# Layer 3's correlation and sum of shifts in 64x64 tiles, its output projection with 64 rows

## The diff under test

The stationary blocks of corr and of out3 are split in four, and only the two blocks of 64x64 on the diagonal (r = 0, 1) are used, since the others are zero. The two halves N of the tokens go to the two halves of the PSUM partitions, so the four products (r, N) of a shift use four different quarters of the array. What ScalarE copies is therefore laid out as (half of the tokens, head) x (half of the heads, 512 tokens), and the one write of it to DRAM becomes six. The output projection has 64 rows for each product, with Wo in another order, twice, in the load of ffn3's weights.

```diff
# packs
-CORR_PACK = ATTN_PACK
+CORR_PACK = dict(wq=KT * D, wk=KT * D, wv=KT * D, bq=2, bk=2, bv=D, bo=D)
-FFN3_PACK = dict(gate=KT * E3, we=KT * E3 * D, be=D)
+FFN3_PACK = dict(gate=KT * E3, we=KT * E3 * D, be=D, wo=2 * KT * D)
+HALF = P // 2
+        def half(i):
+            return slice(i * HALF, (i + 1) * HALF)
# TensorE, corr
-                    for N in range(2):
-                        for u in range(U):
-                            ins = mm(bank(2 * g + N), kst(b, g)[:, u, :], qx[:, g, 16 * u + N * 512:16 * u + N * 512 + 512],
-                                     start=u == 0, stop=u == U - 1)
+                    for u in range(U):
+                        for N in range(2):
+                            for r in range(2):
+                                h = half(r)
+                                ins = mm(psum[half(N), 2 * g + r, :], kst(b, g)[h, u, h], qx[h, g, 16 * u + N * 512:16 * u + N * 512 + 512],
+                                         start=u == 0, stop=u == U - 1, skip_group_check=True)
                     ins.then_inc(co_c, 1)
# TensorE, out3
-                    for N in range(2):
-                        for u in range(U):
+                    for u in range(U):
+                        for N in range(2):
                             at = SP_ - 16 * u + N * 512
-                            ins = mm(bank(2 * g + N), vst(b, g)[:, u, :], roll(2 * b + g)[:, at:at + 512],
-                                     start=u == 0, stop=u == U - 1)
-                        ins.then_inc(o3_o, 1)
+                            for r in range(2):
+                                h = half(r)
+                                ins = mm(psum[half(N), 2 * g + r, :], vst(b, g)[h, u, h], roll(2 * b + g)[h, at:at + 512],
+                                         start=u == 0, stop=u == U - 1, skip_group_check=True)
+                    ins.then_inc(o3_o, 1)
...
-                for i in range(8):
+                eng.wait_ge(ld_f3, 16)
+                for i in range(TI):
                     if i >= 2:
-                        eng.wait_ge(o3_x, 8 * b + i - 1)
-                    for g in range(2):
-                        ins = mm(psum[:, 4 + i % 2, 0:D], ot3[:, g, i * P:(i + 1) * P], w("wo", KT, wattn, CC)[:, g, :],
-                                 start=g == 0, stop=g == 1)
+                        eng.wait_ge(o3_x, TI * b + i - 1)
+                    for a in range(4):
+                        g, r = a // 2, a % 2
+                        for N in range(2):
+                            ins = mm(psum[:, 2 * (i % 2) + N, 0:D], ot3[half(N), g, r * 512 + i * P:r * 512 + (i + 1) * P],
+                                     w3("wo", 4)[half(N), a, :], start=a == 0, stop=a == 3)
                     ins.then_inc(o3_y, 1)
# ScalarE, corr
-                    eng.wait_ge(co_wr, 32 * b)
...
                     eng.wait_ge(co_c, 2 * b + g + 1)
+                    if b and g == 0:
+                        eng.wait_ge(co_wr, 16 * 12 * b)
                     act(c1[g][:, 0:T], psum[:, 2 * g:2 * g + 2, :].rearrange("p a n -> p (a n)"), ACT.Copy).then_inc(co_s, 1)
-                    act(c1[g][:, T:T + 16], psum[:, 2 * g, 0:16], ACT.Copy).then_inc(co_s, 1)
# ScalarE, out3
-                    for N in range(2):
-                        eng.wait_ge(o3_o, 4 * b + 2 * g + N + 1)
-                        act(ot3[:, g, N * 512:(N + 1) * 512], bank(2 * g + N), ACT.Copy).then_inc(o3_s, 1)
+                    eng.wait_ge(o3_o, 2 * b + g + 1)
+                    for r in range(2):
+                        act(ot3[:, g, r * 512:(r + 1) * 512], bank(2 * g + r), ACT.Copy).then_inc(o3_s, 1)
# VectorE, out3
-                for i in range(8):
-                    eng.wait_ge(o3_y, 8 * b + i + 1)
-                    add_x(2 * b, i, psum[:, 4 + i % 2, 0:D]).then_inc(o3_x, 1)
+                for i in range(TI):
+                    eng.wait_ge(o3_y, TI * b + i + 1)
+                    for N in range(2):
+                        ins = add_x(2 * b, TI * N + i, psum[:, 2 * (i % 2) + N, 0:D])
+                    ins.then_inc(o3_x, 1)
# SyncE, corr
-                        eng.wait_ge(co_s, 4 * layer + 2 * g + 2)
-                        eng.dma_start(scr1[a], c1[g]).then_inc(co_wr, 16)
+                        eng.wait_ge(co_s, 2 * layer + g + 1)
+                        for r in range(2):
+                            for N in range(2):
+                                eng.dma_start(scr1[a, half(r), N * 512:(N + 1) * 512], c1[g][half(N), r * 512:(r + 1) * 512])\
+                                    .then_inc(co_wr, 16)
+                            eng.dma_start(scr1[a, half(r), T:T + 16], c1[g][half(0), r * 512:r * 512 + 16]).then_inc(co_wr, 16)
                     for g in range(2):
                         a = 2 * layer + g
-                        eng.wait_ge(co_wr, 16 * 2 * (layer + 1))
+                        eng.wait_ge(co_wr, 16 * 12 * (layer + 1))
```

More of the change, by code:

```diff
@@ L1524, in add_bias @@
                         for t in tiles:
-                            ins = eng.tensor_tensor(x_sb[:, t, :], x_sb[:, t, :], wattn[:, AC["bo"]], ALU.add)
+                            ins = eng.tensor_tensor(x_sb[:, t, :], x_sb[:, t, :], wattn[:, (AC if kind == "attn" else CC)["bo"]], ALU.add)
                         ins.then_inc(signal, 1)
@@ L1740 @@
     arrays["attn2"] = attention(l2["Wq"], l2["Wk"], l2["Wv"], l2["Wo"], zero, zero, zero, zero)
-    arrays["corr"] = packed(CORR_PACK, wq=by_rows(l3["Wq"]), wk=by_rows(l3["Wk"]), wv=by_rows(l3["Wv"]), wo=by_rows(l3["Wo"]),
+    arrays["corr"] = packed(CORR_PACK, wq=by_rows(l3["Wq"]), wk=by_rows(l3["Wk"]), wv=by_rows(l3["Wv"]),
                             bq=per_feature(l3["bq"]), bk=per_feature(l3["bk"]), bv=on_all(l3["bv"]), bo=on_all(l3["bo"]))
@@ L1754 @@
     arrays["ffn2"] = packed(FFN2_PACK, gate=by_rows(f2["gate_weight"].T), gu=by_rows(gu.reshape(-1, D).T), down=down)
-    arrays["ffn3"] = packed(FFN3_PACK, gate=by_rows(f3["Wg"]), we=by_rows(f3["We"].transpose(1, 0, 2).reshape(D, -1)), be=f3["be"])
+    wo = l3["Wo"].reshape(4, HALF, D).transpose(1, 0, 2)
+    arrays["ffn3"] = packed(FFN3_PACK, wo=np.concatenate([wo, wo]), gate=by_rows(f3["Wg"]), we=by_rows(f3["We"].transpose(1, 0, 2).reshape(D, -1)), be=f3["be"])
     arrays["const"], arrays["rope"] = constants()
```

## What the kernel has to compute

```python
Q = (query @ Wq + bq)...; K = (key @ Wk + bk)...; V = (value @ Wv + bv)...   # 16 heads of 16; K, V padded from 154 to 1024 tokens
corr = irfft(rfft(Q) * conj(rfft(K)), n=1024)       # circular correlation over tokens
w, idx = top_k(corr.mean(axis=-1), 6)               # 6 shifts for each head
w = softmax(w)
rolled = V at tokens (t + idx) % 1024
out = sum over k of w[k] * rolled[k]
x = x + out @ Wo + bo
```

## The kernel as it stood

| | before |
|---|---|
| median of 3 runs (lowest to highest) | 2032.16 us (2027.49 to 2035.72) |
| the profiled execution, its span | 2025.4 us |
| TensorE busy (matmuls) | 1400.9 us, 69% |
| VectorE busy | 1255.7 us, 62% |
| ScalarE busy | 415.0 us, 20% |
| mean granted TensorE clock, whole span | 0.822 |
| granted clock, 1699 to 1786 us of the span | 1.00 |
| granted clock, 1786 to 1837 us | 0.98 |
| TensorE busy, 1837 to 1882 us | 44.65 of 45 us |

### Profiler output for the unedited kernel

How to read it: one execution, slowest core, us unless ns; L and a number is a source line. 1 busy time by engine, 2 the same in 40 slices (tenths; PEclk the granted TensorE clock), 3 DMA queues, 4 the chain that set the end, 5 groups by cost and what they waited for, 6 DMA issues and landing times.

```text
span 2025.4 us, 16984 instructions
## 1 busy us (share of the span) xinstructions
PE 1400.9 (69%) x5070; PEld 728.6 (36%) x5070; DVE 1255.7 (62%) x4181; ACT 415.0 (20%) x711; POOL 533.8 (26%) x560
## 2 busy tenths in 40 slices
PE   4566689976736556465627657837737788898998
PEld 2233346543312323222313233323414354344544
DVE  3445533433858878886887888878877244321675
ACT  1323341113113122131204203212210411100110
POOL 1000000000057246254426745753740000011000
PEclk8777789988958867786857877867877899999999
DMA  6433300250198468558686996996863102120000
GB/s 137 116 37 53 52 26 1 29 92 12 31 188 185 90 147 193 102 140 194 133 192 174 193 166 154 191 187 120 195 138 52 44 0 68 34 66 27 11 11 21
DMA packets 101196, 202.63 MB, mean 100 GB/s; under 512 B 27568, under 2 KB 65328, under 8 KB 99952
## 3 DMA queue, kind: packets, MB, share of 16 engines
q0 software_dynamic: 40960, 134.25, 29.8%
q1 hardware_dynamic: 60144, 67.30, 17.9%
HBM read 185.58 MB, written 15.73 MB: 99 GB/s over the span
## 4 chain that ended last, share of the span: by engine, by line
PE 39%; DVE 26%; DMA 17%; POOL 7%; issue 5%; ACT 3%; SPq 1%; ACTq 0%; DVEq 0%
DMA bufB<-scr_queries 8%; POOL ring L1539 7%; DVE m L1199 5%; PE psum L693 4%; DMA ring<-in_table,rowid 3%; PE psum L752 3%; DVE x_sb L1048 3%; PE psum L597 3%; PE psum L763 3%; DMA scr_queries<-bufB 2%; PE psum L523 2%; DVE ring L1043 2%; PE psum L634 2%; PE psum L606 2%; PE psum L663 2%
## 5 line engine op out<-in xcount | busy, mean ns | idle before, releaser
L1539 POOL DMA_INDIRECT ring<-in_table,rowid x512 | 508.9, 994 | 764.5 <-DVE prob L1332 329.7
L495 PE MATMUL psum<-bufB 112*128 112x154 bf16 x768 | 109.5, 316 | 224.9 <-DMA bufB<-scr_queries 184.2
L1048 DVE SCALAR_TENSOR_TENSOR x_sb<-ring,ew,x_sb 128x256 f32<-128x256 f32 x512 | 246.5, 481 | 5.0
L1043 DVE CUSTOM_DVE_ANT_0 ring<-xg,ring 128x256 f32<-128x256 f32 x512 | 212.8, 416 | 13.8 <-DMA ring<-in_table,rowid 13.8
L495 PEld LDWEIGHTS psum<-bufB 112*128 112x128 bf16 x768 | 78.6, 132 | 257.3 <-issue 191.0
L1525 POOL TENSOR_TENSOR x_sb<-x_sb,wattn 128x256 f32<-128x256 f32 x32 | 22.0, 721 | 539.8 <-ACTq L276 286.9
L1199 DVE TENSOR_REDUCE m<-psum 128x6 f32<-128x924 f32 x96 | 103.0, 1115 | 86.9 <-PE psum L495 82.0
L663 PE MATMUL psum<-xt,wf 128*128 128x512 f32 x320 | 148.4, 619 | 10.2 <-DVE bufA L1354 9.0
L1127 DVE TENSOR_TENSOR x_sb<-x_sb,psum 128x256 f32<-128x256 f32 x128 | 50.3, 418 | 125.4 <-PE psum L606 45.6
L817 ACT ACTIVATE thalf<-dots 128x4 f32<-128x4 f32 x128 | 26.2, 205 | 452.8 <-DVE dots L1043 452.1
L693 PE MATMUL psum<-wf,xt 128*128 128x512 f32 x256 | 114.3, 603 | 1.1 <-DVE x_sb L1425 1.0
(11 more groups left out here) (225 smaller groups left out, 2252.8 us busy)
## 6 DMA issues: line engine op xcount, KB each, us to landing
bufB<-scr_queries SPq DMA_DIRECT2D x84, 256.0 KB, 10.0
scr_queries<-bufB SPq DMA_DIRECT2D x12, 768.0 KB, 3.7
ring<-in_table,rowid POOLq DMA_INDIRECT x512, 5.8
wf<-in_ffn SPq DMA_DIRECT2D x1, 3848.0 KB, 21.9
wattn<-in_attn SPq DMA_DIRECT2D x3, 1282.0 KB, 7.6
bufB<-scr_keys SPq DMA_DIRECT2D x42, 80.0 KB, 5.2
ring<-in_ffn SPq DMA_DIRECT2D x1, 2696.5 KB, 22.2
bufA<-scr_roll SPq DMA_DIRECT2D x4, 592.0 KB
```

What stands on the lines that cost most here:

```text
L495: ins = mm(psum[:, pair + z, at:at + S], queries[0:MROW, h, i * P:(i + 1) * P], keys(b)[0:MROW, h, 0:S], start=True, stop=True)
L1043: return eng.tensor_tensor_reduce(row, xg[c % 3][:, i, :], row, 1.0, 0.0, ALU.mult, ALU.add, dots[:, g % 4, j:j + 1])
L1048: return stt(x, ring[:, GRP * (g % (RING // GRP)) + j, D:2 * D], ew[:, g % 4, j:j + 1], x, ALU.mult, ALU.add)
L1539: eng.indirect_dma_start(ring[:, s * GRP + j, :], None, io["table"], bass.IndirectOffsetOnAxis(ap=rowid[c % 3][:, at + j:at + j + 1], axis ...
```

## Forecast, written ahead of the run

TensorE was taken to bound the stretch the change touches, through three blocks of 80 full-array matmuls. Terms 17.3 - 2.5 + 9 + 18 - 1 = 41 us saved, partly lost if small weight loads show; forecast 1991 us, range 1978 to 2022.

## On the chip

The kernel now needs 1.5% less time.

| | before | after |
|---|---|---|
| median of the runs | 2031.09 us (4 runs, 2027.49 to 2035.72) | 1999.43 us (4 runs, 1990.54 to 2002.61) |
| ratio | | 0.9847, 95% interval 0.9822 to 0.9872 |
| the profiled execution, its span | 2025.4 us | 1988.4 us |
| TensorE busy | 1400.9 us, 69% | 1348.7 us, 68% |
| mean granted TensorE clock | 0.822 | 0.806 |

The account below looks back on a forecast made before the run.

Parts of the forecast that it names:

- the forecast's first step: Corr and out3 blocks: 160 quarter-tile instructions, four side by side, replace 80 full ones; a block takes 17.3 us, or 21.
- The way forecast for the slower side: Tiles differing in rows don't overlap: blocks keep 35 us, last projection adds 7, DMAs 5, 2044 us; slower chance 0.08.
- First correlation: 17.3 us off, 2.5 back for the DMAs: First correlation: 17.3 us saved, all on the chain; six DMAs per group at about 0.6 us each cost 2.5 us.
- Second correlation: only 9 us of 17.3 count: Second correlation: another 17.3 us off, but roll reads, twelve writes and the skewed read leave 9 us saved.
- the step that priced it: Ahead of top of batch 1: roll reads issued at 1771, then twelve writes, about 7 us, and skewed read, about 9.
- the 1795 it went on with: Start of top of batch 1, forecast at about 1795 us in place of 1804.00.
- the forecast's 1783: Out3 of batch 0, which needs roll: 29.8 us behind top of batch 0 gives 1781, now 1783.
- the forecast's frame: Forecast times set in the old kernel's frame, where the second correlation's end moves to 1768.
- Last out3: 36.85 us becomes 18.5: Last out3 block: 36.85 us becomes about 18.5, so 18 us saved.
- the longer copy and addition: A longer copy and addition at the ends, forecast to cost 1 us.

## Review

### Why the prediction was nearly right, and where it missed

**The main cause.** The time fell from 2031.1 to 1999.4 us because TensorE's array work in layer 3 halved. Only the diagonal quarters of the stationary blocks hold anything, and four 64x64 tiles run side by side, so a correlation takes 17.4 us in place of 34.6. With all 128 rows put back, everything else as changed, the blocks took 34.6 us again and the kernel 2039.1 us against 2027.7 before: the halved array work is the whole gain. That four quarters overlap was the forecast's first step, argued from tiles of 128x32 in other layers; it held to 0.1 us. The way forecast for the slower side, row halves that don't overlap, didn't come: the projection too, now 64 instructions of 64 rows, took 7.18 us against 7.17. This agrees with the Trainium skill, "TensorEngine Tiling (Array Packing)", section Key Properties, by which different tiles can load weights and multiply in parallel.

"The stretch" below is the time from the first correlation to ffn3, 183.7 us before and 146.4 after, each in one execution. "Top" is the choice of the best shifts; on TensorE it is eight instructions, which wait for the correlation to come back from DRAM (the skewed read). "Roll" is the shifted rows of weights that out3 multiplies; they are read from DRAM too.

**First correlation: 17.3 us off, 2.5 back for the DMAs.** Forecast 14.8, measured 15.2: the block gave 17.2, and the trip through DRAM behind it took 2.0 us longer. That the number of DMAs costs it, as forecast, isn't shown: with three writes for a group in place of six the time from the first correlation to top was 32.9 us, with six 33.0.

**Second correlation: only 9 us of 17.3 count.** Measured 8.5. The reason for the discount was right in kind: transfers, not TensorE, release what follows. With half of the second correlation's products left out, 8.6 us of work, top of batch 1 came only 0.9 us sooner behind its start and the whole stretch was 2.1 us shorter. But the step that priced it was wrong, and the number was luck. The forecast counted 7 us for SyncE to issue twelve writes and 9 us for the skewed read, from the issue of the reads of roll at 1771: that gives 1787, not the 1795 it went on with, and the landing of the writes isn't in it. (Nor does the first group of out3, ahead of top, reach so far: from the forecast's 1783 it would end at 1792.) After the change the same way took 24.5 us: 8.8 until the last write was issued, 6.2 until it had landed, 9.5 for the skewed read and its issue; that it ends at 1795 in the forecast's frame is because the term left out is about as large as the gap in the sum. The issuing didn't count at all. With half as many DMAs of the same bytes SyncE was done 3.2 us earlier, but the skewed reads were still issued 14.9 us behind the reads of roll, and the stretch stayed (146.5 against 146.4 us). The writes waited behind the reads of roll, issued just ahead of them: put first, they landed in 3.2 us in place of 7.3, and top of batch 1 came 2.2 us sooner. The Trainium skill, "DMA: Bandwidth & Descriptors", section "Queues, rings and completion order", says that a DMA engine takes the descriptors of one ring in order; the two landing times agree.

**Last out3: 36.85 us becomes 18.5.** It became 19.9, and with the end behind it 16.1 us were saved, where 18 less 1 for the longer copy and addition were forecast. The mis-sized term: the 36.85 us already held 2.3 us of a low granted clock (0.50 over the first 4 us, behind a wait of 4.57 us), and that part didn't halve; it was 2.5 us after the change, behind 7.60 us. Without it the block is 34.6 us before and 17.4 after.

**What the sum left out: the clock, and scatter of the trips.** TensorE waits more now. Top of batch 0 stood behind a wait of 2.01 us at a granted clock of 1.00 before; now it stands behind 4.03 us at 0.67 and takes 5.3 us for 3.6, which is 1.7 us of the chain. The first group of out3 of batch 0, at 0.82 now, took 2.0 us more than at full clock, but a transfer ended later still and hid that. Filling the waits with idle products brought these blocks and the last out3 back to full speed, 1.7 and 2.5 us on the chain, and yet the stretch was 1.6 us longer: top of batch 1 then waited 3.75 us for the skewed read and took 6.23 us for 3.62, and the fillers overran two waits by about 1 us each. Another 0.9 us were lost between top of batch 1 and the last out3; the kernel before with the new packs lost 2.0 there, so it is no effect of the tiling that could be told from scatter.

**The size.** The parts of the stretch come to 37.3 us where 41 were forecast. Ffn3 took 1.9 us longer in the trace after, so about 35.4 us should show, against 31.7 by the medians. The 3.7 us between lie inside the interval (26 to 36 us) and aren't explained. They may be more than chance: in all six kernels with the new layout the median came out 4 to 8 us worse, against the kernel before, than the stretch did. But no one of them is clear of the scatter, four share the same runs of the kernel before, and all share the one stretch of 183.7 us. One to two of these microseconds are ffn3: from its first product to the end it took 143.8 to 144.7 us in these six executions and 142.7 and 142.8 in the two of the old tiling. In each of the six, two of its blocks of sixteen matmul instructions took 8.8 us in place of 7.1 (at a granted clock of 0.81 in the kernel after); with the old tiling one block did (8.6 and 8.8 us). Why isn't shown. The rest lies in layers 0 to 2. The new packs of weights don't explain it well: alone in the kernel before they measured 1.0003 (0.9988 to 1.0017), at most 3.5 us. The first correlation starts at 1699.0 and 1706.8 us in the two traces of the old tiling and at 1704.2 in the mean of the other six, which scatter from 1697 to 1712. Whether layers 0 to 2 lose a few microseconds stays open.

### What to carry to other kernels

When a stationary block is block-diagonal, its diagonal quarters as 64x64 tiles, with two halves of the moving columns to the two halves of the PSUM partitions, can halve TensorE's time even though the instructions double; here they did, with float32 and 512 columns. Count the saving only up to the point where another chain ends last: here it was nearly all of the first and last block, and half of the second. Before giving a number of DMAs a price, look at what was issued ahead of them to the same queue: here half the number gained nothing and the other order 2.2 us.

### What the runs showed of the hardware

- Writes behind large reads of the same queue landed late, few or many: writes of 256 KB each landed in 7.3 us behind two reads of 592 KB, and in 3.2 us ahead of them; twice as many of 128 KB landed in 6.2 us behind them. SyncE needed 0.60 us for each DMA of 64 partitions, of 128 KB or of 4 KB alike.
- A wait of TensorE could cost more than its length. The eight instructions of top took 3.6 us at a granted clock of 1.00 behind waits of 2.0 and 2.9 us, 5.3 us at 0.67 behind 4.0 us, and 6.23 us at 0.57 behind 3.75 us in the kernel with the fillers. Filling the waits moved that cost and didn't shorten the stretch.
- Loading 64 columns of float32 weights took 133 ns against 190 for 128 columns. The loads of different quarters overlapped: 320 loads of 133 ns kept the loader busy for only 12.0 us, where 160 loads of the full array in the kernel before, 190 ns each, took 30.2 us and didn't overlap.
